# Two chains of a recurrence: the order of their work on VectorE and ScalarE

## The chip, the cores and the metric

The kernel runs on all eight cores of one Trainium2 chip. Each core computes two of the sixteen images and shares nothing with the others. The metric is the device time of the slowest core in microseconds (us), the median of several runs.

## The reference

Four residual layers act on x of 16 images, 32 channels, 256 x 256, each as `x = x + layer(groupnorm(x))`: a 3 x 3 convolution with weights of +1 and -1, a spectral convolution on 16 x 16 modes, a depthwise 3 x 3 convolution with predicted taps, and a diagonal LSTM. Only the last one is touched by the change. It is a scan over 256 columns; the hidden state is shifted by one row in each step, so that it walks along the diagonals of the image:

```python
def step(carry, xt):
    pc, ph = carry
    ph_shift = jnp.pad(ph, ((0, 0), (0, 0), (1, 0)))[:, :, :-1]
    s2s = einsum('oc,bch->boh', W1_prev, ph_shift) + einsum('oc,bch->boh', W1_cur, ph) + b1
    g = xt + s2s
    o, f, i = sigmoid of three quarters of g; gg = tanh of the fourth
    nc = f * pc + i * gg
    nh = o * jnp.tanh(nc)
    return ((nc, nh), nh)
```

## The kernel before

Four phases follow each other: the convolutions and the spectral layer fill the first 620 us, `lstm_phase` (line 1095) the rest. In it the partitions hold 2 images x 32 channels twice: a low half (`LOW`) for the hidden row itself and a high half (`HIGH`) for the same row shifted by one, so that one matmul forms both state products. The free dimension holds the rows of the image. Step t needs only the rows that the diagonals have reached, `rows(t)`, which grows by eight every eight steps up to 256.

Up to t = 119 there is one chain of rows. From t = 120 (`first_of[1]`) the rows are cut in two chains, `chains(t)`: chain 0 from row 0 to `border(t)`, chain 1 from there to `rows(t)`. The border moves at t = 128, 160, 192 and 224 (`grows(t)`), to 77, 93, 109 and 128 rows of chain 0. With t = 120 to 255 that makes 136 steps with two chains.

For one chain c and step t the engines do this, and every engine works through its own queue in the order written in the code:

- TensorE (line 1281): two state matmuls, one for each half of the gates (line 1290), into `sums`, which already holds the input products; then its part of the input sums for the next batch of four steps (line 1265) and some fill matmuls (line 1275), whose results are never used. Chain 0 waits for chain 0's state row and its shift of the step before; chain 1 also for chain 1's state row and its shift. At a growing step chain 0 waits for both.
- ScalarE: `gates` (line 1308), two tanh activations out of `sums`; `cell_tanh` (line 1321), the tanh of the new cell; `shift` (line 1314), which copies the new state row from the low to the high half. Every fourth step up to t = 224 there are two edge copies (line 1338). The sigmoids are formed from tanh, with the factors in the VectorE operations.
- VectorE: `new_cell` (line 1383), the products `fc` (line 1387) and `ig` (line 1390) and their sum `cell` (line 1393); `new_hidden` (line 1396), the state row (line 1403), which waits for `cell_tanh`, with two short operations (lines 1409, 1413) each eighth step for the rows that join. In between it does an `output` piece (line 1435), the residual sum of the last batch, in up to four steps of a batch, and a `late_output` piece (line 1449) for the rows below the diagonals, from the edge copies.
- SP stores a finished block of 32 columns (line 1216) when its pieces are done.

In the order before, ScalarE does gates 0, shift 1 of the step before (not at a growing step, where it was done at the end of the last step), tanh 0, edge copies, gates 1, shift 0, tanh 1. VectorE does cell 0, output piece, state row 0, cell 1, late piece, state row 1. So the two chains stand about half a step apart.

Of the kernel before, what the change touches and what calls it, by code (L numbers as in the profile page):

```python
# [1094 lines left out]
def lstm_phase(nc, src, out, stats, wx, wxb, wh, bias):  # L1095
# [6 lines left out]
    with ExitStack() as ctx:  # L1102
# [43 lines left out]
        def rows(t):  # L1146


            return min(H, T * (t // T + 1) + 1)
# [3 lines left out]
        def border(t):  # L1153


            if t < first_of[1]:
                return rows(t)
            e = t // EPOCH * EPOCH
            return max((rows(e + EPOCH // 2) + 1) // 2, rows(e + EPOCH - 1) - HALF)

        def chains(t):

            return [(0, 0, border(t)), (1, border(t), rows(t))][:1 if t < first_of[1] else 2]

        def done(k, t):

            return t + 1 - first_of[k]
# [5 lines left out]
        def pieces(m):  # L1173

            live = CW * (BATCH * m // CW + 1)
            return [(half, a, min(a + PIECE, live - HALF * half, HALF))
                    for half in range(2) for a in range(0, min(live - HALF * half, HALF), PIECE)]

        def late(n):

            live, r = CW * (n + 1), 16
            two = [(slice(0, P), a, a + r) for a in range(live, HALF, r)]
            return two + [(HIGH, a, a + r) for a in range(max(live - HALF, 0), min(live, HALF) if n < 4 else HALF, r)]

        def late_at(t):

            n, i = t // CW - 1, t % CW
            if t < 4 * EPOCH:
                i = i - CW // 4 if n == 0 else i
                i = i // 4 * 2 + i % 4 - 2 if i >= 0 and i % 4 > 1 else -1  # L1190
            return (n, late(n)[i]) if n >= 0 and 0 <= i < len(late(n)) else None
# [108 lines left out]
        @block.scalar  # L1300
        def _(act):

            act.wait_ge(link, 2)
            nc.scalar.activation(root[:], veps[:], ACT.Sqrt).then_inc(root_ready, 1)
            act.wait_ge(cleared, 1)
            nc.scalar.activation(cells[:, :, 0:PAD], ones[:], ACT.Copy, scale=st[:, 0:1]).then_inc(margin_ready, 1)

            def gates(c, t, r0, r1):
                for k in range(2):
                    act.wait_ge(sums_ready[k][c], done(c, t))  # L1310
                    nc.scalar.activation(gate[k][:, r0:r1], sums[:, c, t // BATCH % 2, k, 0:r1 - r0, t % BATCH], ACT.Tanh,  # L1311
                                         bias=bias[:, k:k + 1]).then_inc(gates_ready[k][c], 1)

            def shift(c, t, r0, r1):

                if c == len(chains(t)) - 1 and t + 1 < STEPS:
                    r1 = rows(t + 1)
                act.wait_ge(hid_ready[c], done(c, t) + (c == 0))
                nc.scalar.activation(hid[HIGH, t % RING, r0 + 1:r1 + 1], hid[LOW, t % RING, r0:r1], ACT.Copy).then_inc(shift_ready[c], 1)  # L1319

            def cell_tanh(c, t, r0, r1):
                act.wait_ge(cell_ready[c], done(c, t))
                nc.scalar.activation(tc[:, r0:r1], cell[:, r0:r1], ACT.Tanh, scale=0.5).then_inc(tanh_ready[c], 1)  # L1323

            for t in range(STEPS):
                now = chains(t)
                gates(*now[0][:1], t, *now[0][1:])
                if t > first_of[1] and not grows(t):
                    shift(1, t - 1, *chains(t - 1)[1][1:])
                cell_tanh(0, t, *now[0][1:])  # L1330
                if t % BATCH == 0 and 0 < t <= STEPS - CW:

                    c, t0 = len(chains(t - 1)) - 1, t - BATCH
                    act.wait_ge(hid_ready[c], done(c, t - 1) + (c == 0))
                    if c == 1:
                        act.wait_ge(shift_ready[c], done(c, t - 1))
                    for of, at in ((LOW, rows(t0) - 1), (HIGH, rows(t0))):
                        ins = nc.scalar.copy(edge[of, t0:t], hid[of, t0 % RING:t0 % RING + BATCH, at])  # L1338
                    ins.then_inc(edge_kept, 1)
                if len(now) == 2:  # L1340
                    gates(1, t, *now[1][1:])
                    shift(0, t, *now[0][1:])
                    cell_tanh(1, t, *now[1][1:])
                    if t + 1 == STEPS or grows(t + 1):
                        shift(1, t, *now[1][1:])
            act.wait_ge(finished, STEPS // BATCH)
            store(act, CHUNKS - 1, range(1, 2))

        @block.vector
        def _(dve):  # L1350
# [32 lines left out]
            def new_cell(c, t, r0, r1):  # L1383
                now, i = slice(r0, r1), done(c, t)

                dve.wait_ge(gates_ready[0][c], i)
                v.scalar_tensor_tensor(out=fc[:, now], in0=gate[0][LOW, now], scalar=1.0, in1=cell[:, now],  # L1387
                                       op0=ALU.add, op1=ALU.mult)
                dve.wait_ge(gates_ready[1][c], i)
                v.scalar_tensor_tensor(out=ig[:, now], in0=gate[0][HIGH, now], scalar=1.0, in1=gate[1][HIGH, now],  # L1390
                                       op0=ALU.add, op1=ALU.mult).then_inc(parts_ready[c], 1)
                dve.wait_ge(parts_ready[c], i)
                v.scalar_tensor_tensor(out=cell[:, now], in0=fc[:, now], scalar=0.5, in1=ig[:, now],  # L1393
                                       op0=ALU.mult, op1=ALU.add).then_inc(cell_ready[c], 1)

            def new_hidden(c, t, r0, r1):
                now, i = slice(r0, r1), done(c, t)
                dve.wait_ge(tanh_ready[c], i)
                h = hid[:, t % RING]
                more = rows(t + 1) - r1 if t + 1 < STEPS and r1 == rows(t) else 0  # L1400

                for of, shift in ((LOW, 0), (HIGH, 1))[:1 if t >= first_of[1] else 2]:
                    ins = v.scalar_tensor_tensor(out=h[of, r0 + shift:r1 + shift], in0=gate[1][LOW, now], scalar=1.0, in1=tc[:, now],  # L1403
                                                 op0=ALU.add, op1=ALU.mult)
                    if more:

                        wide = [NB * C, more]
                        last = slice(r1 - 1, r1)
                        v.scalar_tensor_tensor(out=h[of, r1 + shift:r1 + more + shift], in0=gate[1][LOW, last].broadcast_to(wide), scalar=1.0,
                                               in1=tc[:, last].broadcast_to(wide), op0=ALU.add, op1=ALU.mult)  # L1410
                if more:
                    dve.wait_ge(cell_ready[c], i)
                    ins = v.tensor_copy(cell[:, r1:r1 + more], cell[:, r1 - 1:r1].broadcast_to([NB * C, more]))  # L1413
                ins.then_inc(hid_ready[c], 1)
# [25 lines left out]
            def late_output(n, piece):  # L1440

                of, a, b = piece
                lanes, t0 = of.stop - of.start, CW * n
                dve.wait_ge(edge_kept, (n + 1) * CW // BATCH)
                while parts_in.n < len(PARTS) - 1:
                    dve.wait_ge(img_loaded[parts_in.n], 32)
                    parts_in.next()
                h = edge[of, t0:t0 + CW].rearrange("p (a t) -> p a t", a=1).broadcast_to([lanes, b - a, CW])
                v.scalar_tensor_tensor(out=chunk[of, n % 2, a:b], in0=h, scalar=0.5, in1=cells[of, a:b, PAD + t0:PAD + t0 + CW],  # L1449
                                       op0=ALU.mult, op1=ALU.add).then_inc(filled, 1)  # L1450

            parts_in = Count(0)
            for t in range(STEPS):
                m, tau = t // BATCH, t % BATCH
                now = chains(t)
                for c, r0, r1 in now:
                    new_cell(c, t, r0, r1)
                    if c == 0 and len(now) == 2 and m and tau < len(pieces(m - 1)):
                        output(m - 1, tau)
                    if c == 1 and late_at(t):  # L1460
                        late_output(*late_at(t))
                    new_hidden(c, t, r0, r1)
                if len(now) == 1:
                    if m and tau < len(pieces(m - 1)):
                        output(m - 1, tau)
                    if late_at(t):
                        late_output(*late_at(t))
# [107 lines left out]
```

## Time and profile before

| | us |
|---|---|
| median of 3 runs | 1381.69 (1380.05 to 1386.1) |
| the profiled execution, its time | 1382.3 |
| its span on the slowest core (core 6) | 1380.5 |
| spans of the eight cores | 1369.2 to 1380.5 |
| first step with two chains, chain 0's gates start | 925.06 |
| last shift of the last step starts | 1361.53 |
| TensorE matmul busy over the span | 1036.6 (75%) |
| VectorE busy | 831.6 (60%) |
| ScalarE busy | 669.0 (48%) |
| granted clock of the eight cores, mean | 0.944 to 0.959 |

Busy shares over the whole span mix four phases. For a recurrence what counts is the time from one step to the next, which is read from the start times of one instruction that occurs once in a step, and the waits between the engines within a step. In the timeline a line is: start in us, duration in us, engine, source line, operation, output tile, input tiles, shape, count; in brackets the idle time of the engine before it and what ended it. The matmuls of one state row stand there as x4: two matmuls, each of them recorded as two.

### The profile page before, as it was taken

The numbers are of one execution on the slowest core, as the hardware profiler recorded it, in microseconds if no ns is written. First come the engines' busy times: TensorE is split into PE (matmuls) and PEld (weight loads), VectorE is DVE, ScalarE is ACT, GpSimd is POOL, SyncE is SP. The second block draws the span as 40 slices with busy tenths as digits, with TensorE's granted clock in tenths as the row PEclk, the third lists the DMA queues.
The fourth block names the chain that finished last, engine by engine and source line by source line (L and its number), as shares of the span: only waits on it lengthen the run. The fifth ranks groups of instructions, "written<-read, shape, count | busy, mean of one in ns | idle before, by whom it ended". The sixth has DMA issues, their size and how long they took to land.

```text
span 1380.5 us, 19179 instructions; the slowest of 8 cores (1369.2 to 1380.5 us)
## 1 busy us (share of the span) xinstructions
PE 1036.6 (75%) x6664; PEld 708.7 (51%) x6664; DVE 831.6 (60%) x2649; ACT 669.0 (48%) x1917; POOL 55.6 (4%) x49
## 2 busy tenths in 40 slices
PE   0499997689599899986766766668887776776772
PEld 0133332367334343345666656667777666666661
DVE  4467333756535453343456565766777777887883
ACT  0144342637085534422333333346776776776773
POOL 0000000044400000000000000000000000000000
PEclk9999999789699999989999999999999999999995
DMA  9597784994792133449930450050500502203106
GB/s 194 110 247 192 192 265 100 257 225 89 140 202 62 46 95 92 98 111 197 198 53 14 48 54 8 1 61 1 62 1 1 62 1 36 27 1 43 20 1 61
DMA packets 240592, 126.58 MB, mean 92 GB/s; under 512 B 139600, under 2 KB 239376, under 8 KB 240464
## 3 DMA queue, kind: packets, MB, share of 16 engines
q1 hardware_dynamic: 228864, 119.00, 44.2%
q0 software_dynamic: 1408, 4.49, 1.3%
q10 hardware_dynamic: 10224, 1.86, 1.0%
q8 instruction: 54, 0.88, 0.3%
q14 instruction: 42, 0.34, 0.1%
HBM read 70.50 MB, written 50.33 MB: 88 GB/s over the span
## 4 chain that ended last, share of the span: by engine, by line
DVE 26%; ACT 13%; PE 10%; issue 4%; DMA 2%; SPq 0%; DVEq 0%
PE sums_ls L1290 8%; ACT gate_ls L1311 7%; DVE ig_ls L1390 6%; DVE cell_ls L1393 6%; DVE hid_ls L1403 6%; DVE fc_ls L1387 5%; ACT tc_ls L1323 4%; DVE chunk_ls L1435 3%; DMA img_ls<-x 2%; PE sums_ls L1275 1%; ACT hid_ls L1319 1%; PE sums_ls L1265 1%; DVE chunk_ls L1449 1%; ACT edge_ls L1338 1%; DVE cell_ls L1413 0%
## 5 line engine op out<-in xcount | busy, mean ns | idle before, releaser
L1290 PE MATMUL sums_ls<-hid_ls,wh 128*128 128x128 f32 (+3 forms) x1568 | 275.3, 299 | 201.5 <-ACT hid_ls L1319 106.9
L1290 PEld LDWEIGHTS sums_ls<-hid_ls,wh 128*128 128x128 f32 x1568 | 211.5, 196 | 258.7 <-DVE hid_ls L1403 140.3
L300 PE MATMUL cps_l<-xb_l,wf_l 128*64 128x512 f32 x744 | 335.3, 605 | 0.0
L1311 ACT ACTIVATE gate_ls<-sums_ls,bias 128x128 f32<-128x128 f32 (+27 forms) x784 | 223.1, 331 | 143.6 <-PE sums_ls L1290 137.0
L1265 PE MATMUL sums_ls<-img_ls,wx 128*128 128x128 f32 (+10 forms) x1344 | 210.8, 274 | 5.2 <-DMA img_ls<-x 5.2
L425 ACT ACTIVATE oc_l<-cps_l,nb_l 128x512 f32<-128x512 f32 x128 | 87.9, 687 | 238.0 <-PE cps_l L300 222.9
L1323 ACT ACTIVATE tc_ls<-cell_ls 64x77 f32<-64x77 f32 (+27 forms) x392 | 108.5, 277 | 169.3 <-DVE cell_ls L1393 169.3
L1265 PEld LDWEIGHTS sums_ls<-img_ls,wx 128*128 128x128 f32 x1344 | 186.7, 195 | 5.5 <-DMA img_ls<-x 4.6
L298 PE MATMUL cps_l<-xa,wf_l 128*64 128x512 f32 x384 | 179.6, 616 | 8.4 <-issue 8.4
L1403 DVE SCALAR_TENSOR_TENSOR hid_ls<-gate_ls,tc_ls 64x93 f32<-64x93 f32 (+27 forms) x512 | 120.6, 235 | 90.6 <-ACT tc_ls L1323 87.2
L586 DVE BATCH_NORM_STATS2 ost_l<-oc_l 128x6 f32<-128x512 f32 x128 | 82.1, 683 | 144.9 <-ACT oc_l L425 144.7
L298 PE MATMUL cps_l<-xa_l,wf_l 128*64 128x512 f32 x384 | 166.1, 593 | 0.0
L1387 DVE SCALAR_TENSOR_TENSOR fc_ls<-gate_ls,cell_ls 64x77 f32<-64x77 f32 (+27 forms) x392 | 94.7, 242 | 100.9 <-ACT gate_ls L1311 92.0
L1275 PE MATMUL sums_ls<-wh 128*128 128x128 f32 x936 | 141.6, 282 | 0.0
L1275 PEld LDWEIGHTS sums_ls<-wh 128*128 128x128 f32 x936 | 122.0, 194 | 0.0
L298 PEld LDWEIGHTS cps_l<-xa_l,wf_l 128*64 128x64 f32 x384 | 51.7, 136 | 106.4 <-issue 99.2
L298 PEld LDWEIGHTS cps_l<-xa,wf_l 128*64 128x64 f32 x384 | 50.6, 140 | 105.3 <-issue 98.5
L1393 DVE SCALAR_TENSOR_TENSOR cell_ls<-fc_ls,ig_ls 64x77 f32<-64x77 f32 (+27 forms) x392 | 95.1, 243 | 13.5
L1390 DVE SCALAR_TENSOR_TENSOR ig_ls<-gate_ls 64x77 f32<-64x77 f32 (+27 forms) x392 | 96.5, 246 | 8.8 <-ACT gate_ls L1311 1.6
L300 PEld LDWEIGHTS cps_l<-xb_l,wf_l 128*64 128x64 f32 x744 | 99.2, 138 | 0.1
L1435 DVE SCALAR_TENSOR_TENSOR chunk_ls<-hid_ls,img_ls 64x256 f32<-64x256 f32 (+10 forms) x208 | 90.9, 456 | 8.4 <-DMA img_ls<-x 5.3
L1319 ACT ACTIVATE hid_ls<-hid_ls 64x128 f32<-64x128 f32 (+15 forms) x272 | 76.8, 283 | 12.0 <-DVE cell_ls L1413 2.1
(173 smaller groups left out, 831.4 us busy)
## 6 DMA issues: line engine op xcount, KB each, us to landing
x<-oc_l SPq DMA_DIRECT2D x252, 128.0 KB, 2.4
out_dram<-chunk_ls SPq DMA_DIRECT2D x15, 1024.0 KB, 14.1
img_ls<-x SPq DMA_DIRECT2D x6, 2048.0 KB, 32.1
xa<-in_x_dram SPq DMA_DIRECT2D x32, 256.0 KB, 11.1
xa_l<-in_x_dram SPq DMA_DIRECT2D x32, 256.0 KB, 7.9
xa<-x SPq DMA_DIRECT2D x8, 1024.0 KB, 7.9
xh_md<-x SPq DMA_DIRECT2D x8, 1024.0 KB, 15.9
xa<-x SPq DMA_DIRECT2D x32, 256.0 KB, 8.1
```

The source lines that it names most:

```text
L298: ins = nc.tensor.matmul(cps[0:2 * C, b], wf[u][:, dw], xa[u][:, k:k + GK, dw:dw + W], **f)
L300: ins = nc.tensor.matmul(cps[2 * C:P, b], wf[u][:, dw], copy_b[:, :, dw:dw + W], **f)
L1265: nc.tensor.matmul(sums[:, c, m % 2, k, a - r0:b - r0], tile(wx[half], k), x, start=a == r0, stop=False, skip_group_check=True)
L1275: nc.tensor.matmul(to, tile(wh, 0), tile(wh, 1), start=alone, stop=alone, skip_group_check=True)
L1290: nc.tensor.matmul(sums[:, c, m % 2, k, 0:width(c, t), tau], tile(wh, k), hid[:, (t - 1) % RING, r0:r0 + width(c, t)], start=False, stop=T ...
L1311: nc.scalar.activation(gate[k][:, r0:r1], sums[:, c, t // BATCH % 2, k, 0:r1 - r0, t % BATCH], ACT.Tanh, bias=bias[:, k:k + 1]).then_inc(g ...
L1323: nc.scalar.activation(tc[:, r0:r1], cell[:, r0:r1], ACT.Tanh, scale=0.5).then_inc(tanh_ready[c], 1)
L1387: v.scalar_tensor_tensor(out=fc[:, now], in0=gate[0][LOW, now], scalar=1.0, in1=cell[:, now], op0=ALU.add, op1=ALU.mult)
L1390: v.scalar_tensor_tensor(out=ig[:, now], in0=gate[0][HIGH, now], scalar=1.0, in1=gate[1][HIGH, now], op0=ALU.add, op1=ALU.mult).then_inc(p ...
L1393: v.scalar_tensor_tensor(out=cell[:, now], in0=fc[:, now], scalar=0.5, in1=ig[:, now], op0=ALU.mult, op1=ALU.add).then_inc(cell_ready[c], 1)
L1403: ins = v.scalar_tensor_tensor(out=h[of, r0 + shift:r1 + shift], in0=gate[1][LOW, now], scalar=1.0, in1=tc[:, now], op0=ALU.add, op1=ALU.mult)
L1435: ins = v.scalar_tensor_tensor(out=chunk[both[half], buf, a:b, at:at + BATCH], in0=of, scalar=0.5, in1=cells[both[half], a:b, PAD + t0:PAD ...
```

## The change

ScalarE and VectorE get a new order in steps with two chains; no instruction is added or removed, and TensorE, SP and GpSimd keep theirs. ScalarE does chain 1's gates directly behind shift 1, ahead of chain 0's cell tanh and the edge copies. VectorE makes the new cells of both chains first, then state row 0, the output piece, state row 1, and the late piece last. In steps with one chain both orders are as they were.

```diff
@@ ScalarE
                 gates(*now[0][:1], t, *now[0][1:])
                 if t > first_of[1] and not grows(t):
                     shift(1, t - 1, *chains(t - 1)[1][1:])
+                if len(now) == 2:
+                    gates(1, t, *now[1][1:])
                 cell_tanh(0, t, *now[0][1:])
                 if t % BATCH == 0 and 0 < t <= STEPS - CW:
...
                     ins.then_inc(edge_kept, 1)
                 if len(now) == 2:
-                    gates(1, t, *now[1][1:])
                     shift(0, t, *now[0][1:])
                     cell_tanh(1, t, *now[1][1:])
                     if t + 1 == STEPS or grows(t + 1):
@@ VectorE
                 now = chains(t)
                 for c, r0, r1 in now:
                     new_cell(c, t, r0, r1)
+                for c, r0, r1 in now:
+                    new_hidden(c, t, r0, r1)
                     if c == 0 and len(now) == 2 and m and tau < len(pieces(m - 1)):
                         output(m - 1, tau)
-                    if c == 1 and late_at(t):
-                        late_output(*late_at(t))
-                    new_hidden(c, t, r0, r1)
+                if len(now) == 2 and late_at(t):
+                    late_output(*late_at(t))
                 if len(now) == 1:
```

## Rows read from the trace of the kernel before

**Rows 1.** Timeline of ScalarE, chain 0's tanh at t = 120 and t = 255

```profile
926.14 0.26 ACT L1323 ACTIVATE tc_ls<-cell_ls 64x61 f32<-64x61 f32 x1 [0.55 <-DVE cell_ls L1393]
...
1358.79 0.31 ACT L1323 ACTIVATE tc_ls<-cell_ls 64x128 f32<-64x128 f32 x1 [0.34 <-DVE cell_ls L1393]
```

**Rows 2.** Chain of waits in order of time, 1091 to 1094 (start, duration, what)

```profile
1091.89 0.56 ACT gate_ls L1311 x2
...
1092.47 0.29 ACT hid_ls L1319
...
1092.90 0.44 PE sums_ls L1290 x2
...
1093.36 0.35 ACT gate_ls L1311
```

**Rows 3.** Timeline, 1070 to 1076, chains of 93 and 76 rows

```profile
1070.67 0.25 DVE L1403 SCALAR_TENSOR_TENSOR hid_ls<-gate_ls,tc_ls 64x93 f32<-64x93 f32 x1
...
1070.96 0.28 ACT L1319 ACTIVATE hid_ls<-hid_ls 64x93 f32<-64x93 f32 x1 [0.23 <-DVE hid_ls L1403]
...
1071.38 0.65 PE L1290 MATMUL sums_ls<-hid_ls,wh 128*128 128x93 f32 x4 [0.66 <-ACT hid_ls L1319]
...
1073.35 0.55 ACT L1311 ACTIVATE gate_ls<-sums_ls,bias 128x76 f32<-128x76 f32 x2
...
1073.70 0.23 DVE L1387 SCALAR_TENSOR_TENSOR fc_ls<-gate_ls,cell_ls 64x76 f32<-64x76 f32 x1
...
1074.22 0.23 DVE L1393 SCALAR_TENSOR_TENSOR cell_ls<-fc_ls,ig_ls 64x76 f32<-64x76 f32 x1
...
1074.35 0.65 PE L1290 MATMUL sums_ls<-hid_ls,wh 128*128 128x93 f32 x4 [0.40 <-ACT hid_ls L1319]
...
1075.74 0.25 DVE L1393 SCALAR_TENSOR_TENSOR cell_ls<-fc_ls,ig_ls 64x93 f32<-64x93 f32 x1
...
1075.91 0.59 DVE L1435 SCALAR_TENSOR_TENSOR chunk_ls<-hid_ls,img_ls 64x256 f32<-64x256 f32 x1
```

**Rows 4.** Timeline, 1061 to 1064, a late piece and the edge copies

```profile
1061.80 0.69 DVE L1449 SCALAR_TENSOR_TENSOR chunk_ls<-edge_ls,img_ls 64x512 f32<-64x512 f32 x1
...
1063.69 0.39 ACT L1338 COPY edge_ls<-hid_ls 64x4 f32<-64x4 f32 x2
```

**Rows 5.** Timeline, 1347 to 1352, chains of 128 rows, t from 252 on

```profile
1347.60 0.62 ACT L1311 ACTIVATE gate_ls<-sums_ls,bias 128x128 f32<-128x128 f32 x2
...
1348.00 0.28 DVE L1387 SCALAR_TENSOR_TENSOR fc_ls<-gate_ls,cell_ls 64x128 f32<-64x128 f32 x1
1348.25 0.31 ACT L1319 ACTIVATE hid_ls<-hid_ls 64x128 f32<-64x128 f32 x1
...
1348.61 0.28 DVE L1393 SCALAR_TENSOR_TENSOR cell_ls<-fc_ls,ig_ls 64x128 f32<-64x128 f32 x1
...
1348.70 0.68 PE L1290 MATMUL sums_ls<-hid_ls,wh 128*128 128x128 f32 x4 [0.92 <-ACT hid_ls L1319]
...
1350.31 1.20 PE L1290 MATMUL sums_ls<-hid_ls,wh 128*128 128x128 f32 x4 [0.92 <-ACT hid_ls L1319]
...
1351.11 0.80 ACT L1311 ACTIVATE gate_ls<-sums_ls,bias 128x128 f32<-128x128 f32 x2 [0.26 <-PE sums_ls L1290]
```

**Rows 6.** Windows: length, busy PE, PEld, DVE, ACT, POOL; granted clock, DMA share, GB/s

```profile
872.00:880.00 8.00, 5.11 (x41) 4.53 (x40) 6.11 (x22) 2.23 (x8) 0.00 (x0) 1.00 0.00 1
...
950.00:960.00 10.00, 8.91 (x48) 8.20 (x46) 7.28 (x27) 5.99 (x23) 0.00 (x0) 0.66 0.01 2
...
1300.00:1310.00 10.00, 7.14 (x51) 6.13 (x52) 8.31 (x31) 6.93 (x25) 0.00 (x0) 1.00 0.01 2
...
1340.00:1350.00 10.00, 5.52 (x37) 4.50 (x36) 8.42 (x30) 7.18 (x25) 0.00 (x0) 0.97 0.00 0
1350.00:1360.00 10.00, 5.96 (x20) 4.63 (x20) 7.12 (x23) 6.42 (x20) 0.00 (x0) 0.50 0.01 2
```

**Rows 7.** Timeline of TensorE at the growing step t = 128

```profile
949.15 0.64 PE L1290 MATMUL sums_ls<-hid_ls,wh 128*128 128x77 f32 x4 [1.67 <-ACT hid_ls L1319]
```

## The prediction

> **What bounds the kernel now.** The edit touches only steps in which two chains run, t = 120 to 255, so I looked at that stretch first, in the timeline of ScalarE. Chain 0's cell tanh stands once in every step: at 926.14 us for t = 120 and at 1358.79 us for t = 255 [rows 1]. That is 432.65 us for 135 steps, 3.205 us each on average. Everything before 925 us and after the last step is untouched.
>
> Next I read the chain of waits in an undisturbed step, to see what a step is made of. The reader is to see that it runs through ScalarE and TensorE alone [rows 2]: a gate pair (start 1091.89), behind it on ScalarE the shift copy of the other chain (1092.47, so 0.58 later), then TensorE's state matmuls for that chain (1092.90, 0.43 later), then that chain's gate pair (1093.36, 0.46 later). Half a step is 0.58 + 0.43 + 0.46 = 1.47 us; the other half is the same with the chains exchanged, 2.94 us together. The timeline agrees: chain 0's state matmuls start at 1071.38 and 1074.35, 2.97 us apart [rows 3]. VectorE's cell and state work of one chain lies in the half step of the other and costs nothing in such a step. The mean of 3.205 is above 2.94 because of longer rows later, and because an output piece (0.59 us), a late piece (0.69) or the edge copies (0.39) sometimes stand in front of a state row or a gate pair [rows 3, 4].
>
> Last I read the two ends of the sizes (93 + 76 rows in [rows 3], 128 + 128 in [rows 5]) and the granted clock [rows 6].
>
> **The change part by part.** *Both orders together.* No instruction is added or taken away; only two queues are reordered. I follow the ring of the new order. ScalarE now runs: gates of chain 0, shift of chain 1 for the step before, gates of chain 1, tanh 0, edge copies, shift 0, tanh 1. VectorE runs: cell 0, cell 1, state row 0, output piece, state row 1, late piece. State row 0 therefore stands behind cell 1, which waits for chain 1's gates. Behind that wait on VectorE stand both state rows and both pieces, and ScalarE's shift 0 waits for state row 0, TensorE for shift 0, and the next gates for TensorE. On ScalarE, chain 1's gates wait for TensorE with tanh 0, the edge copies, shift 0 and tanh 1 queued behind them.
>
> The first half of a step keeps its length, gates 0 to shift 1 to TensorE to gates 1: 1.47 us. In the second half, 0.58 from gates to shift becomes longer. From [rows 3]: gates 1 to the first cell product 0.35 (1073.35 to 1073.70), from there to the cell sum 0.52 (to 1074.22), from the cell sum to the next instruction on VectorE that waits for nothing 0.17 (1075.74 to 1075.91), and from the start of state row 0 to its shift 0.29 (1070.67 to 1070.96, where ScalarE stood idle for it). That is 1.33 us where 0.58 stood, so the half is 1.33 + 0.43 + 0.46 = 2.22 and the step 3.69 us: 0.75 more than the undisturbed step now.
>
> At 128 + 128 rows [rows 5] give gates to shift 0.65 (1347.60 to 1348.25), shift to TensorE 0.45 (to 1348.70), gates to cell product 0.40 (to 1348.00), from there to the cell sum 0.61 (to 1348.61); with 0.17, 0.46 and state row to shift 0.32 (the row is 0.03 longer), a step is 0.65 + 0.45 + 0.46 + 0.40 + 0.61 + 0.17 + 0.32 + 0.45 + 0.46 = 3.97 us.
>
> Rows of both chains together grow from 129 to 256. By the code the mean over t = 120 to 251 is 191, and between 3.69 (169 rows) and 3.97 (256) that lies at 3.76 us. 132 x 3.76 = 496.3 us.
>
> *The last steps.* From t = 252 on TensorE has no sums left for a later batch. Its clock falls to the lower level: state matmuls 0.68 at 1348.70, 1.20 at 1350.31; matmul to gates 0.80 instead of 0.46; the gate pair 0.80 instead of 0.62 [rows 5], granted clock 0.50 [rows 6]. Each half step gets 0.34 + 0.18 = 0.52 longer, a step 1.04: 3 x 5.0 = 15.0 us. Steps together 511.3 against 432.65: **+78.7 us**. The first tanh 0 comes later in lockstep, behind gates 1, and what follows the last one is shorter by about the same; I take nothing for the two.
>
> *Moved pieces.* The output piece (0.59) now stands between the state rows. While it runs, ScalarE does shift 0 and then tanh 1, for which state row 1 has to wait anyway. The late piece (0.69) comes after state row 1; chain 1's cell comes only about 2 us later. The edge copies end about 0.55 + 0.26 + 0.39 = 1.20 us after gates 1 start (gate pair of [rows 3], a tanh of [rows 1], the copies of [rows 4]); shift 0 starts at 1.33. All are covered, at no cost; if the cover of the edge copies is missed, 0.1 us in one step of four, 3 us in all. What they cost now is in the 432.65 and comes back this way. No DMA is moved: SP's stores still wait for the same pieces, and no work of POOL is passed.
>
> *Growing steps.* Four times (t = 128, 160, 192, 224) the border between the chains moves, and TensorE has to wait for both shifts. Now TensorE sits idle for 1.67 us there [rows 7] and the clock falls after it: 0.66 over 950 to 960 us [rows 6]. In lockstep shift 1 comes after tanh 1 and state row 1 instead of behind gates 0: about 1.0 us later for chain 0, of which 0.25 comes back since chain 1's matmuls need not wait again. With one or two steps at the lower clock (1.04 each), about 2.25 each, **+9 us** (bounds 0 and 14).
>
> *TensorE's clock in the other steps.* TensorE's work per step stays at about 0.714 x 3.205 = 2.3 us (7.14 of 10 us at 1300, clock 1.00 [rows 6]), spread over 3.7 to 4.0 us. Two rows lie around that: 5.11 busy of 8 us at 872, clock kept at 1.00, and 5.52 of 10 at 1340, after which it falls to 0.50. The step after t = 192 lies between them. The bounds are no low step, and all 60 steps from t = 192 to 251 low, 60 x 1.04 = 62 us; being nearer to the row that kept the clock, I take one in ten: **+6 us**.
>
> The sum is 78.7 + 9 + 6 = 93.7. The profiled execution took 1382.3 us (span 1380.5), 0.6 over the median of 1381.69. 1382.3 + 93.7 - 0.6 = 1475.4: **1475 us**.
>
> **The rivals.** *The clock stays low for most of the later steps.* If the wider gaps keep TensorE at the lower level from t = 192 on, 54 more steps cost 1.04: 1531 us. For it speaks the fall at 1350 [rows 5, 6]; against it that a low step makes TensorE busier, after which the clock rose again in the growing steps.
>
> *The clock never falls.* Then the last three steps take 4.0, the growing ones only 0.75: 1475.4 - 6 - 6 - 3 = 1460 us. Against it: at 1350.31 the matmuls were slow although the gaps before them were 0.92 us [rows 5]. The Trainium skill (TensorE: Matmul & The Clock Gate, section "HAM oscillation — how this bites in real kernels") puts the danger in long gaps of idling, and by that rule gaps like those here would leave the clock up; the rows just named disagree with it.
>
> *Faster: the pieces come off the path and the ring keeps its length.* If state row 0 did not in fact wait for chain 1, each step would take the undisturbed 2.94 to 3.12 us (twice 0.65 + 0.45 + 0.46), 2.98 on average, 132 x 2.98 + 3 x 4.16 = 406 us, 27 us less: 1355. It decides from where cell 1 ends: it would have to be done 0.75 us earlier after gates 0, so gates 1 would have to start 0.7 instead of 1.47 after gates 0. Shift 1 and the matmuls between them take 0.43 + 0.46 alone, behind a gate pair of 0.58, so I see no room.
>
> *The change does nothing*, because the engines take what is ready: 1382. Against it: the idle times in front of shift 0 and of the gate pairs, with later work queued, show that each queue runs in its order [rows 3, 5].
>
> **How the numbers follow.** Chances: forecast 0.70, clock low 0.17, clock never falling 0.07, faster 0.04, nothing 0.02. For the range: the ring's terms may be off by 0.1 us a step (13 us either way), the growing steps by -9 to +5, the clock from -6 to +56, of which I take some two thirds upward, so that only the worse part of the second case is left out. 1475 - 25 is 1450; 1475 + 50 is 1525. Below and above lies some 0.2. Half a per cent, 7 us, is about what a measurement of this kernel tells from no change. Faster 0.04, same 0.02, slower 0.94.
>
> **What the profile after would show.** Right: chain 0's tanh spaced by 3.6 to 4.0 us, evenly, with output pieces making no difference; ScalarE idle about 0.6 us before gates 1 (until TensorE) and about 0.45 before shift 0 (until VectorE's state row); state row 0 following cell 1 at once; the chain of waits running through cell 1, state row 0, shift 0, TensorE, gates 0, shift 1, TensorE, gates 1. Wrong: state row 0 starting before cell 1; spacing of 3.0 (faster rival); granted clock well under 0.9 in the windows after 1200 us (low clock), or 1.00 in all of them, the last steps too. The forecast is wrong if the state matmuls of chain 1 are held up by TensorE's own queue, by the sums ahead, which would lengthen the first half.

## The result and the profile after

The new order takes 1528.79 us (median, 1525.07 to 1533.49) against 1382.66 for the kernel before: a ratio of 1.1037, 95% interval 1.1008 to 1.1066. The forecast was 1475 us with a range up to 1525. The direction and the longer ring were as forecast; the size was not, and the time lies just outside the range. On one chip, half of the cores ran at a lower clock and longer than the rest, whatever the kernel: for runs there no ratio is given, and only traces are read.

The page of the kernel after (part 2, the granted clock in 40 slices of the span; part 4, the chain that ended last):

```profile
PEclk9999998796999999799999998999787566567765
...
PE 24%; DVE 16%; ACT 13%; issue 4%; DMA 2%; SPq 0%; DVEq 0%
PE sums_ls L1290 18%; ACT gate_ls L1311 8%; DVE hid_ls L1404 5%; DVE ig_ls L1391 4%; PE sums_ls L1265 4%; DVE cell_ls L1394 4%; ACT hid_ls L1319 3%; DVE fc_ls L1388 2%; ACT tc_ls L1323 2%; PE sums_ls L1275 2%; DMA img_ls<-x 2%; DVE cell_ls L1414 0%; DVE hid_ls L1410 0%; SPq L1222 0%; DVE chunk_ls L1436 0%
```

The reader should see two things. The state matmuls have 18% of the chain of waits, more than any other line, and the late slices of the clock, from the 29th on, read 5 to 8 instead of 9.

The timeline of ScalarE with chain 0's tanh at t = 120 and t = 255, which answers to [rows 1]:

```profile
925.82 0.24 ACT L1323 ACTIVATE tc_ls<-cell_ls 64x61 f32<-64x61 f32 x1
...
1503.28 0.30 ACT L1323 ACTIVATE tc_ls<-cell_ls 64x128 f32<-64x128 f32 x1
```

That is 577.46 us for 135 steps against 432.65: 144.8 us more. The spans differ by 1524.2 - 1380.5 = 143.7, so the whole loss lies here.

A step at the full clock in the timeline of the kernel after, chains of 93 and 76 rows, which answers to [rows 3]:

```profile
1077.56 0.57 ACT L1311 ACTIVATE gate_ls<-sums_ls,bias 128x93 f32<-128x93 f32 x2 [0.32 <-PE sums_ls L1290]
...
1078.15 0.27 ACT L1319 ACTIVATE hid_ls<-hid_ls 64x76 f32<-64x76 f32 x1
...
1078.56 0.68 PE L1290 MATMUL sums_ls<-hid_ls,wh 128*128 128x128 f32 x4
...
1079.06 0.55 ACT L1311 ACTIVATE gate_ls<-sums_ls,bias 128x76 f32<-128x76 f32 x2 [0.64 <-PE sums_ls L1290]
...
1079.42 0.23 DVE L1388 SCALAR_TENSOR_TENSOR fc_ls<-gate_ls,cell_ls 64x76 f32<-64x76 f32 x1 [0.36 <-ACT gate_ls L1311]
...
1079.93 0.23 DVE L1394 SCALAR_TENSOR_TENSOR cell_ls<-fc_ls,ig_ls 64x76 f32<-64x76 f32 x1
1080.09 0.24 DVE L1404 SCALAR_TENSOR_TENSOR hid_ls<-gate_ls,tc_ls 64x93 f32<-64x93 f32 x1
1080.25 0.58 DVE L1436 SCALAR_TENSOR_TENSOR chunk_ls<-hid_ls,img_ls 64x256 f32<-64x256 f32 x1
1080.36 0.28 ACT L1319 ACTIVATE hid_ls<-hid_ls 64x93 f32<-64x93 f32 x1 [0.59 <-DVE hid_ls L1404]
...
1080.78 0.65 PE L1290 MATMUL sums_ls<-hid_ls,wh 128*128 128x93 f32 x4 [1.16 <-ACT hid_ls L1319]
```

From gates 0 (1077.56) the ring runs over shift 1, TensorE, gates 1 (1079.06), the cell of chain 1, state row 0 (1080.09, at once behind the cell sum), shift 0 and TensorE (1080.78); 0.47 later, at 1081.25, gates 0 come again. That is 3.69 us, the number of the forecast. The output piece at 1080.25 lies beside it and costs nothing.

A step at the lower clock, 120 us later in the same trace:

```profile
1201.10 1.13 PE L1290 MATMUL sums_ls<-hid_ls,wh 128*128 128x93 f32 x4 [0.76 <-ACT hid_ls L1319]
...
1201.84 0.77 ACT L1311 ACTIVATE gate_ls<-sums_ls,bias 128x93 f32<-128x93 f32 x2 [0.57 <-PE sums_ls L1290]
...
1202.63 0.28 ACT L1319 ACTIVATE hid_ls<-hid_ls 64x100 f32<-64x100 f32 x1
...
1203.06 1.20 PE L1290 MATMUL sums_ls<-hid_ls,wh 128*128 128x128 f32 x4
...
1203.87 0.77 ACT L1311 ACTIVATE gate_ls<-sums_ls,bias 128x100 f32<-128x100 f32 x2 [0.95 <-PE sums_ls L1290]
1204.25 0.26 DVE L1388 SCALAR_TENSOR_TENSOR fc_ls<-gate_ls,cell_ls 64x100 f32<-64x100 f32 x1 [1.07 <-ACT gate_ls L1311]
...
1205.42 0.28 ACT L1319 ACTIVATE hid_ls<-hid_ls 64x93 f32<-64x93 f32 x1 [0.62 <-DVE hid_ls L1404]
...
1205.85 1.13 PE L1290 MATMUL sums_ls<-hid_ls,wh 128*128 128x93 f32 x4 [0.86 <-ACT hid_ls L1319]
```

It is the same ring, with state matmuls of 1.13 and 1.20 instead of 0.65 and 0.68: 4.75 us from 1201.10 to 1205.85. A full-clock step of this stretch takes about 3.8, so a low one costs 0.95 (forecast 1.04).

How many there are is the surprise. The table is worked out from the starts of chain 0's tanh in each trace; a step counts as low when one of its state matmul groups lasts over 0.8 us. Each cell gives the mean step in us, and behind the slash the low steps. The last two columns are experiments told below.

| t | steps | before | after | more fills | fewer fills |
|---|---|---|---|---|---|
| 120 to 127 | 8 | 3.08 / 1 | 4.03 / 4 | 3.63 / 0 | 4.37 / 7 |
| 128 to 159 | 32 | 3.10 / 3 | 3.68 / 1 | 3.63 / 0 | 4.59 / 32 |
| 160 to 191 | 32 | 3.18 / 2 | 4.35 / 20 | 3.77 / 0 | 4.55 / 26 |
| 192 to 223 | 32 | 3.28 / 3 | 4.57 / 25 | 3.92 / 0 | 4.59 / 25 |
| 224 to 251 | 28 | 3.25 / 0 | 4.55 / 21 | 4.03 / 0 | 4.52 / 18 |
| 252 to 254 | 3 | 3.82 / 3 | 5.00 / 3 | 4.46 / 2 | 5.00 / 3 |
| sum, us | 135 | 432.65 / 12 | 577.46 / 74 | 517.65 / 2 | 615.76 / 111 |

The table is of the slowest core of each trace, and the other cores agree: over all eight, 8 to 14 steps run low before, 60 to 74 after, 0 to 2 with more fills and 106 to 116 with fewer, and the sums are 430.3 to 435.4, 566.7 to 577.5, 516.7 to 518.6 and 613.5 to 618.3 us.

The full-clock steps alone average 3.63, 3.74, 3.89 and 3.99 us in the four long rows of the kernel after; the forecast's line between 3.69 and 3.97 gives 3.63, 3.73, 3.83 and 3.93 there. Windows of the kernel after (columns as in [rows 6]):

```profile
1060.00:1070.00 10.00, 6.41 (x52) 6.00 (x51) 6.10 (x24) 5.96 (x25) 0.00 (x0) 1.00 0.00 1
...
1090.00:1110.00 20.00, 16.80 (x75) 15.95 (x75) 11.47 (x42) 10.15 (x36) 0.00 (x0) 0.50 0.65 70
...
1200.00:1225.00 25.00, 19.65 (x82) 17.81 (x81) 13.81 (x50) 12.37 (x43) 0.00 (x0) 0.50 0.00 0
...
1236.10:1256.60 20.50, 17.58 (x76) 16.42 (x76) 10.50 (x41) 10.83 (x37) 0.00 (x0) 0.50 0.69 75
1256.60:1263.40 6.80, 3.98 (x31) 3.53 (x31) 4.74 (x17) 3.71 (x14) 0.00 (x0) 1.00 0.00 0
1263.40:1283.90 20.50, 17.55 (x77) 16.34 (x76) 10.56 (x39) 10.93 (x37) 0.00 (x0) 0.50 0.00 0
```

TensorE is busy 16.80 of 20 us from 1090 to 1110, and yet its clock stays at the lower level, 1.2 GHz, throughout. It does rise again, and falls again: the last three windows show 6.8 us at the full clock between two low stretches of 20.5 us. From t = 120 to the last steps the trace has twenty low stretches, of 3.4 to 34.1 us.

### The profile page after: what moved, and what is told of

Its sections match the earlier page's. It is cut to its first block, busy times and chain, and to the rows that moved or that the text cites. A ratio compares the mean times of both kernels' runs of the same rounds, so it can differ in the third digit from the quotient of the medians.

```text
span 1524.2 us, 19179 instructions; the slowest of 8 cores (1506.8 to 1524.2 us)
## 1 busy us (share of the span) xinstructions
PE 1134.0 (74%) x6664; PEld 801.6 (53%) x6664; DVE 830.0 (54%) x2649; ACT 673.3 (44%) x1917; POOL 55.0 (4%) x49
## 4 chain that ended last, share of the span: by engine, by line
PE 24%; DVE 16%; ACT 13%; issue 4%; DMA 2%; SPq 0%; DVEq 0%
PE sums_ls L1290 18%; ACT gate_ls L1311 8%; DVE hid_ls L1404 5%; DVE ig_ls L1391 4%; PE sums_ls L1265 4%; DVE cell_ls L1394 4%; ACT hid_ls L1319 3%; DVE fc_ls L1388 2%; ACT tc_ls L1323 2%; PE sums_ls L1275 2%; DMA img_ls<-x 2%; DVE cell_ls L1414 0%; DVE hid_ls L1410 0%; SPq L1222 0%; DVE chunk_ls L1436 0%
## 5 line engine op out<-in xcount | busy, mean ns | idle before, releaser
L1290 PE MATMUL sums_ls<-hid_ls,wh 128*128 128x128 f32 (+3 forms) x1568 | 329.2, 343 | 249.6 <-ACT hid_ls L1319 155.0
L1290 PEld LDWEIGHTS sums_ls<-hid_ls,wh 128*128 128x128 f32 x1568 | 255.7, 232 | 310.4 <-DVE hid_ls L1404 244.1
L1311 ACT ACTIVATE gate_ls<-sums_ls,bias 128x128 f32<-128x128 f32 (+27 forms) x784 | 237.5, 334 | 308.4 <-PE sums_ls L1290 298.5
L1265 PE MATMUL sums_ls<-img_ls,wx 128*128 128x128 f32 (+10 forms) x1344 | 257.4, 318 | 5.2 <-DMA img_ls<-x 5.2
L1265 PEld LDWEIGHTS sums_ls<-img_ls,wx 128*128 128x128 f32 x1344 | 236.8, 243 | 5.5 <-DMA img_ls<-x 4.7
L1275 PE MATMUL sums_ls<-wh 128*128 128x128 f32 x936 | 145.7, 288 | 0.0
L1275 PEld LDWEIGHTS sums_ls<-wh 128*128 128x128 f32 x936 | 126.0, 199 | 0.0
```

The lines of the kernel that those rows point to most:

```text
L1265: nc.tensor.matmul(sums[:, c, m % 2, k, a - r0:b - r0], tile(wx[half], k), x, start=a == r0, stop=False, skip_group_check=True)
L1275: nc.tensor.matmul(to, tile(wh, 0), tile(wh, 1), start=alone, stop=alone, skip_group_check=True)
L1290: nc.tensor.matmul(sums[:, c, m % 2, k, 0:width(c, t), tau], tile(wh, k), hid[:, (t - 1) % RING, r0:r0 + width(c, t)], start=False, stop=T ...
```

## The experiments

Two theories stood after the result. The first: the ring is as forecast, and the rest is TensorE's clock. The second: chain 1's matmuls are held up by what TensorE has queued ahead of them, and the low clock only comes along. And it was open which of the two orders makes the ring long.

**More fills.** Both orders of the change, and fill matmuls that add zeros to the sums ahead, three behind chain 1's sums in each two-chain step and one more behind chain 0's from t = 192 on. `zero` is a new tile that GpSimd clears once.

```diff
+        def ZEROS(c, t):
+            return 3 if c == 1 else 1 if t >= 6 * EPOCH else 0
...
+            def zero_fill(c, t):
+                for _ in range(ZEROS(c, t)):
+                    nc.tensor.matmul(sums[:, c, (t // BATCH + 1) % 2, 0, HALF - BLOCK:], tile(wh, 0), zero[:],
+                                     start=False, stop=False, skip_group_check=True)
...
                         fill(c, t)
+                    if t >= first_of[1]:
+                        zero_fill(c, t)
```

> Both orders, and more fill matmuls that add zeros: three behind chain 1's sums in every two-chain step, one behind chain 0's from t = 192 on, also in the last batch. Clock theory (some 74 of 135 steps ran at TensorE's lower level and cost about 1 us more each): granted clock near 1.00, steps 3.55 to 4.0, 1455 to 1475 us. Rival (chain 1's matmuls are held up by what TensorE has queued in front of them): more in its queue makes the steps longer, over 1530 us.

1475.09 us, on a chip on which the kernel before took 1389.67: ratio 1.0624, interval 1.0600 to 1.0647. So more work on TensorE made the kernel faster than with the change alone. Windows of this kernel:

```profile
1000.00:1100.00 100.00, 86.53 (x676) 79.59 (x674) 62.35 (x256) 58.35 (x233) 0.00 (x0) 1.00 0.10 11
1100.00:1200.00 100.00, 80.48 (x609) 72.02 (x608) 62.30 (x246) 58.02 (x223) 0.00 (x0) 1.00 0.19 22
1200.00:1300.00 100.00, 84.42 (x645) 76.15 (x643) 67.89 (x247) 59.08 (x220) 0.00 (x0) 1.00 0.19 22
1300.00:1400.00 100.00, 79.50 (x602) 71.75 (x602) 67.28 (x236) 57.88 (x204) 0.00 (x0) 1.00 0.19 22
```

The clock is 1.00 from 1000 to 1400, and two low steps are left. The two-chain steps take 517.65 us, 59.8 less than with the change alone. Its full-clock steps are as long as those of the change alone or up to 0.04 us longer (3.63, 3.77, 3.92 and 4.03 in the four long rows), so what the fills change is how many steps run low. The 59.8 us are the price of the clock in the change, and 517.65 - 432.65 = 85.0 is what the ring, the growing steps and the last steps cost. The rival from TensorE's queue wanted more than 1530 us and falls.

**Fewer fills.** Both orders, without chain 0's fills in two-chain steps.

```diff
             if t // BATCH + 1 == STEPS // BATCH or c == 1:
                 return 0
+            if t >= first_of[1]:
+                return 0
```

> Both orders, without the fill matmuls of chain 0 in two-chain steps (t = 120 to 191 had one or two). Clock theory: the steps of t = 128 to 159, which kept the full clock, fall to the lower one too, most of the 32 and more of the next 32 at about 1 us each: 1550 to 1575 us. Rival (TensorE's queue in front of chain 1 makes the steps long): less in it, 1528 us or less.

1573.43 us, ratio 1.1363 (1.1290 to 1.1436). Windows of this kernel:

```profile
1000.00:1100.00 100.00, 80.52 (x329) 72.90 (x327) 47.53 (x204) 50.67 (x187) 0.00 (x0) 0.50 0.20 22
1100.00:1200.00 100.00, 75.99 (x330) 69.11 (x330) 54.17 (x208) 51.87 (x186) 0.00 (x0) 0.55 0.20 22
```

All 32 steps from t = 128 to 159, of which the change alone had one low, now run low at 4.59 us, 0.91 more. Taking matmuls out of TensorE's queue cost 38.3 us in the two-chain steps (615.76 - 577.46), as the clock theory had it.

**One fill instead of three** behind chain 1's sums, none more behind chain 0's (`return 1 if c == 1 else 0`).

> Both orders, with one zero-adding fill matmul behind chain 1's sums in each two-chain step instead of three (and none more behind chain 0's). Clock theory: the number of steps at the lower level lies between the 74 without and the 2 with three to four of them, 15 to 45, each at about 1 us: 1485 to 1515 us. Rival (the gain of the three fills is not the clock but something that any fill brings): as with three, 1470 to 1480.

Only the trace is read of this run, so the expected times can't be tested. The four cores at the higher clock have 16 to 22 low steps and take 524.9 to 533.1 us for the two-chain steps: between 74 and 2 low steps, at the lower end of what was expected. The rival, that any fill brings what three bring, comes near: the sum is 7 to 15 us above that with three, and the low steps are what is left. On the core with 16 low steps, ten of them lie at t = 192 to 223, where chain 0 has no fills of its own; but it has none from 224 to 251 either, where one step ran low, so this does not explain them.

**VectorE's order alone**, ScalarE as before.

```diff
                 for c, r0, r1 in now:
                     new_cell(c, t, r0, r1)
+                for c, r0, r1 in now:
+                    new_hidden(c, t, r0, r1)
                     if c == 0 and len(now) == 2 and m and tau < len(pieces(m - 1)):
                         output(m - 1, tau)
-                    if c == 1 and late_at(t):
-                        late_output(*late_at(t))
-                    new_hidden(c, t, r0, r1)
+                if len(now) == 2 and late_at(t):
+                    late_output(*late_at(t))
```

> VectorE's new order alone, ScalarE as before. Ring theory: state row 0 still stands behind cell 1, which waits for chain 1's gates, so the ring is the same as with both orders (3.6 to 4.0 us a step at the full clock, about 1 us more at the lower clock); the edge copies now stand ahead of chain 1's gates again, some 0.2 us in every fourth step. 1520 to 1545 us, as with both orders or a little more. Rival (each order costs its share): about half of the 146 us, 1450 us.

1550.47 us, ratio 1.1199 (1.1127 to 1.1271): more than with both orders, and just above the expected 1520 to 1545. The timeline of this kernel:

```profile
1043.16 0.55 ACT L1311 ACTIVATE gate_ls<-sums_ls,bias 128x76 f32<-128x76 f32 x2
...
1043.52 0.23 DVE L1387 SCALAR_TENSOR_TENSOR fc_ls<-gate_ls,cell_ls 64x76 f32<-64x76 f32 x1 [0.73 <-ACT gate_ls L1311]
...
1044.03 0.23 DVE L1393 SCALAR_TENSOR_TENSOR cell_ls<-fc_ls,ig_ls 64x76 f32<-64x76 f32 x1
...
1044.19 0.22 DVE L1403 SCALAR_TENSOR_TENSOR hid_ls<-gate_ls,tc_ls 64x77 f32<-64x77 f32 x1
...
1044.44 0.27 ACT L1319 ACTIVATE hid_ls<-hid_ls 64x77 f32<-64x77 f32 x1 [0.74 <-DVE hid_ls L1403]
```

From gates 1 to shift 0 it is 1044.44 - 1043.16 = 1.28 us, where 0.58 stood before and 1.33 was forecast for both orders, with ScalarE idle 0.74 for the state row. So VectorE's order alone makes the ring long. Its full-clock steps at t = 148 to 158 are 3.63 to 3.68 where no edge copies stand in them, as with both orders, and 3.88 to 3.92 where they do; 89 steps ran low.

**ScalarE's order alone**, VectorE as before.

```diff
                     shift(1, t - 1, *chains(t - 1)[1][1:])
+                if len(now) == 2:
+                    gates(1, t, *now[1][1:])
                 cell_tanh(0, t, *now[0][1:])
...
                 if len(now) == 2:
-                    gates(1, t, *now[1][1:])
                     shift(0, t, *now[0][1:])
```

> ScalarE's new order alone, VectorE as before. Ring theory: state row 0 waits for tanh 0, which now stands behind chain 1's gates: gates 0 to gates 1 1.47 us, gates 1 to tanh 0 0.57, tanh and state row to shift 0 about 0.6, then 0.43 + 0.46: 3.5 to 3.6 us a step at 169 rows instead of 3.69, some 0.1 to 0.2 less than with both. With the clock falling as with both orders 1500 to 1520 us; with it falling less 1450 to 1490. Rival (each order costs its share): 1450 us, with steps near 3.3 at the full clock.

1462.85 us, ratio 1.0522 (1.0480 to 1.0564). The timeline of this kernel, one turn of the ring:

```profile
1099.82 0.25 DVE L1404 SCALAR_TENSOR_TENSOR hid_ls<-gate_ls,tc_ls 64x93 f32<-64x93 f32 x1 [1.07 <-ACT tc_ls L1323]
...
1100.10 0.28 ACT L1319 ACTIVATE hid_ls<-hid_ls 64x93 f32<-64x93 f32 x1 [0.31 <-DVE hid_ls L1404]
...
1100.52 0.65 PE L1290 MATMUL sums_ls<-hid_ls,wh 128*128 128x93 f32 x4 [0.86 <-ACT hid_ls L1319]
...
1102.49 0.56 ACT L1311 ACTIVATE gate_ls<-sums_ls,bias 128x84 f32<-128x84 f32 x2 [0.64 <-PE sums_ls L1290]
...
1102.95 0.27 ACT L1323 ACTIVATE tc_ls<-cell_ls 64x93 f32<-64x93 f32 x1
...
1103.25 0.25 DVE L1404 SCALAR_TENSOR_TENSOR hid_ls<-gate_ls,tc_ls 64x93 f32<-64x93 f32 x1 [0.58 <-ACT tc_ls L1323]
```

State row 0 waits for tanh 0, which stands behind chain 1's gates: 3.43 us from state row to state row, just under the expected 3.5 to 3.6, since tanh 0 starts 0.46 behind the gate pair and not 0.57. Only 26 steps ran low, so the time lies in the lower of the two expected bands. The rival, that each order costs its share, gave nearly the same time here, but it wanted 1450 us for VectorE's order alone and steps near 3.3 in this one. The costs do not add: either order alone closes a long ring (3.43 us here with 93 + 84 rows, 3.63 to 3.68 above), and with VectorE's in place ScalarE's takes some 0.25 us off the steps with edge copies.

**The order of before, mended where it lost.** The runs point at two losses in the kernel before: the edge copies in front of chain 1's gates, and the twelve low steps. Three kernels take them up, each run on two chips; the ratios are from the second. The first moves the edge copies ahead of tanh 0:

```diff
-                cell_tanh(0, t, *now[0][1:])
                 if t % BATCH == 0 and 0 < t <= STEPS - CW:
...
                     ins.then_inc(edge_kept, 1)
+                cell_tanh(0, t, *now[0][1:])
```

> The order of before, with the edge copies ahead of tanh 0, where ScalarE stands idle for some 0.3 us, instead of behind it, in front of chain 1's gates. Ring theory: every fourth step up to t = 224 is 0.2 to 0.25 us longer than its neighbours because of them; some 26 steps lose most of that: 3 to 6 us less, ratio 0.996 to 0.998. Rival (the output piece in those steps sets their length, not the copies): no difference.

> The edge copies alone ahead of tanh 0, on an undisturbed chip. The trace had 421.9 us against 432.65, with 7 instead of 10 to 12 low steps: 7 to 10 us less, ratio 0.992 to 0.995. Rival (the output piece sets the length of those steps): no difference.

1374.15 us against 1385.06: ratio 0.9927 (0.9916 to 0.9939). The rival, that the output piece sets the length of those steps, falls. The first expectation, 3 to 6 us, was too low: four full-clock steps in a row are together 0.23 to 0.39 us shorter from t = 128 to 223, which is some 7 us, and besides 5 to 9 steps run low on the eight cores instead of 8 to 14. Why fewer run low was not tried.

The second puts zero-adding fills at the growing steps and in the last batch only, with the same `zero_fill`:

```diff
+            if t // BATCH + 1 == STEPS // BATCH:
+                return 2
+            return 0 if c == 0 else 5 if grows(t + 1) else 3 if grows(t) else 0
```

> The order of before, with zero-adding fills only where its clock fell: five behind chain 1's sums ahead of a growing step, three in it, two per half step in the last batch. Clock theory: of the 12 steps at the lower level most go, at about 1 us each: 8 to 12 us less than before, ratio 0.991 to 0.994. Rival (in the old order the growing step's own wait, not the clock, is what costs): within 2 us of before.

> The fills alone, on an undisturbed chip. The trace had 426.6 us and no low step against 432.65: 5 to 6 us less, ratio 0.995 to 0.997. Rival (the growing step's wait costs, not the clock): no difference.

1382.44 us, ratio 0.9980 (0.9967 to 0.9994): 2.6 us less, where 8 to 12 and then 5 to 6 were expected. Both were too high. On the eight cores of the second chip none to three low steps are left, and the two-chain steps take 426.9 to 429.4 us against 430.3 to 435.4 in the kernel before. The rival is right in part: on a core without any low step the four growing steps still take 4.21, 4.35, 4.50 and 4.67 us, next to 2.87, 2.93, 3.03 and 3.16 for the steps before them. That is 5.7 us of extra time that these fills do not remove.

The third has both edits:

> Both edits of the two kernels above on the order of before. If they don't touch each other: 11 to 18 us less than before, ratio 0.987 to 0.992.

> The order of before with the fills at the growing and last steps and the edge copies ahead of tanh 0, on an undisturbed chip. The trace of a core that ran undisturbed had the two-chain steps in 418.7 us against 432.65 of before: 13 to 14 us less, ratio 0.989 to 0.992.

1370.85 us, ratio 0.9909 (0.9887 to 0.9931): the two-chain steps take 418.7 to 419.6 us on the eight cores, against 421.3 to 424.7 with the edge copies moved alone, while the intervals of the two ratios overlap. The timeline of ScalarE in this kernel, in a step with edge copies:

```profile
1016.34 0.27 ACT L1334 ACTIVATE hid_ls<-hid_ls 64x76 f32<-64x76 f32 x1
1016.69 0.40 ACT L1352 COPY edge_ls<-hid_ls 64x4 f32<-64x4 f32 x2
1017.12 0.27 ACT L1338 ACTIVATE tc_ls<-cell_ls 64x77 f32<-64x77 f32 x1
1017.29 0.52 ACT L1326 ACTIVATE gate_ls<-sums_ls,bias 128x76 f32<-128x76 f32 x2
```

And the same four instructions in the kernel before, in another order:

```profile
1075.41 0.27 ACT L1319 ACTIVATE hid_ls<-hid_ls 64x84 f32<-64x84 f32 x1
1076.02 0.28 ACT L1323 ACTIVATE tc_ls<-cell_ls 64x93 f32<-64x93 f32 x1 [0.34 <-DVE cell_ls L1393]
1076.21 0.39 ACT L1338 COPY edge_ls<-hid_ls 64x4 f32<-64x4 f32 x2
1076.62 0.55 ACT L1311 ACTIVATE gate_ls<-sums_ls,bias 128x84 f32<-128x84 f32 x2
```

In the mended kernel the copies lie where ScalarE stood idle (0.34 us at 1076.02), and the gates follow tanh 0 directly, 0.17 us after its start instead of 0.60.

## Why the prediction was wrong, point by point

*Both orders together (the ring): held.* 3.69 us at 93 + 76 rows was forecast and measured. With the clock kept up, the steps of t = 120 to 254 took 517.65 us; the forecast had 511.3 for the ring and the last steps, and some 3 for the path of the growing steps. At the upper end the forecast ring was a little short: in the same kernel a step of 256 rows (t = 248 to 251) takes 4.08 to 4.09 us against 3.97.

*Growing steps: held for the path, not for the clock.* Each of the four is 0.49 to 0.72 us longer than the step before it in the kernel with more fills (for instance 4.16 against 3.67 at t = 159), for which the forecast had 0.75. The one or two low steps counted for each were small beside what followed.

*Moved pieces: held.* Full-clock steps with an output piece, a late piece or the edge copies do not differ from their neighbours: in the kernel after those from t = 144 to 150 are all 3.63 us, and in the kernel with more fills the means of the four steps of a batch lie within 0.01 us of each other.

*The last steps: held.* 5.00 us each in the kernel after, as forecast.

*TensorE's clock in the other steps: this step failed.* The forecast took one step in ten from t = 192 on, six steps and 6 us; with the low steps counted for growth, 12 us. There were 74 low steps of 135, 20 of them between 160 and 191, where I had counted none outside growth. The price of the clock was 59.8 us, 48 more than that (1.6 of them lie in the last three steps, which the forecast counted apart); the ring, the growing and the last steps are 3 more than forecast (85.0 for 81.7), and the result lies 54 over the forecast. Two readings went wrong. I placed the new step between a row that kept the clock (872) and one that lost it (1340) and took it to be nearer the first. By the forecast's own figures it was not: 2.3 us of work in steps of 3.83 to 3.93 is a busy share of 0.59 to 0.60, the middle of 0.64 and 0.55. Nor did the share tell the two apart afterwards, as this window of the kernel after shows:

```profile
1161.10:1171.30 10.20, 6.42 (x48) 5.74 (x49) 7.01 (x27) 5.99 (x24) 0.00 (x0) 1.00 0.01 2
```

TensorE was busy 6.42 of 10.20 us, hardly less than at 872 or at 1060 (6.41 of 10) where the clock stayed, and from 1171.3 on the clock was 0.50 for 20.5 us. And against the rival of a low clock I set that a low step makes TensorE busier, after which the clock rises. The windows above show it busier and the clock at 0.50 for 20 and 25 us on end. In the kernel before, the low stretch behind a growing step had come to an end soon, and from that I drew the rule; in windows of the kernel before it looked like this:

```profile
951.00:956.00 5.00, 4.64 (x22) 4.38 (x21) 3.29 (x12) 2.78 (x12) 0.00 (x0) 0.50 0.00 0
956.00:960.00 4.00, 3.27 (x23) 2.82 (x21) 3.04 (x12) 2.81 (x11) 0.00 (x0) 0.89 0.01 4
```

There TensorE was busy for nearly the whole stretch. In the lockstep ring it stands idle 0.76 to 0.86 us in low steps like those shown, while VectorE does cell 1 and state row 0 and ScalarE shift 0 (1201.10 and 1205.85 above). This gap does not go away at the lower clock, since VectorE and ScalarE set it. That the gap is what makes the low stretches long is not shown; the clock did rise behind stretches with such gaps, as at 1256.6 above, only later, and it fell again soon.

*The rivals.* The low clock from t = 192 on gave 1531 us, close to the 1528.79 measured, and got a chance of 0.17; its price per step was nearly right (1.04 for 0.95). That its time came so near is luck in part: the low steps began earlier than it said and did not fill the stretch, and the two errors largely cancel. The sign given for it, a granted clock well under 0.9 in the windows after 1200 us, is what the trace shows. The clock that never falls is what the kernel with more fills nearly shows: 85.0 us over before in the two-chain steps, where the rival had 78. The rule of the Trainium skill named with it (TensorE: Matmul & The Clock Gate, section "HAM oscillation — how this bites in real kernels") would have left the clock up in the change; the trace disagrees, with 74 low steps, though TensorE's longest gap from t = 120 to 251, the growing steps aside, was 1.34 us. The faster rival asked for state row 0 not to wait for chain 1; it starts 0.16 us after cell 1's sum does. That the change does nothing is out.

## What to carry to other kernels

Follow the ring of a recurrence through every queue in its new order: it is closed by the instruction that stands in front of the one that is needed, and here the sum of such starts gave the step of 169 rows to 0.01 us and that of 256 rows to 0.12. Then ask what the longer step does to the engine whose clock depends on its work: the same matmuls spread over a longer step can lose the clock, and that cost 60 of 145 us here. Bound such a state by its whole stretch and not by a fraction, and look for a row that shows how it ends before counting on its end.

## What the runs showed of the hardware

The lower clock can last although TensorE is busy: 0.50 from 1090 to 1110 us with 16.80 of 20 us busy, and from 1000 to 1100 in the kernel with fewer fills with 80.52 of 100, while after a stretch of 4.64 of 5 it rose. What exactly makes it rise was not tried. And fill matmuls that multiply zeros keep the clock up: 1.00 from 1000 to 1400 us in the kernel with more fills, whose added matmuls all work on a tile of zeros.
